# Slot-tile pairs of one batch spread between the quarters of the next, scatters at half the distance, and wide matmuls for two experts

## What was changed

Three things change. Of the 12 pairs of a batch, the first five come after its own quarters, and the other seven come between and after the next batch's quarters: one after the first, two after the second, one after the third, three after the fourth. Of batch 6, eight pairs come before the first quarter of the last batch and four right after it. The two buffers of split inputs now alternate along this new order (`LOOKS`). The gathers of a batch follow its last pair, and the routing of a batch waits for the gathers two batches back. The scatters are planned 1.5 us apart instead of 3 us. And a unit of a quarter, which held two tiles for one block of weights (an expert or half of the shared expert), now holds one tile for two blocks: its first products are 6 matmuls of 512 columns instead of 12 of 256. The pairs keep 12 of 256. The second products keep their number and size.

```diff
+def later_pairs(n, q):
+
+    if n == B - 1:
+        return (range(8, SLOT_PAIRS), (), (), ())[q]
+    return ((5,), (6, 7), (8,), range(9, SLOT_PAIRS))[q]
+
+
+def early_pairs(n):
+
+    return () if n == B - 1 else range(8 if n == B - 2 else 5)
+
+
+LOOKS = []
+for n in range(B):
+    for q in range(QS):
+        LOOKS.append((n, q))
+        LOOKS += [(n - 1, QS + u) for u in later_pairs(n, q)] if n else []
+    LOOKS += [(n, QS + u) for u in early_pairs(n)]
...
-SCATTER_APART = 3000
+SCATTER_APART = 1500
...
-    SHARE_FROM, SHARE_TO, PAIRS_TO, MIX_TO = 0.12, 0.5, 1.05, 1.2
+    SHARE_FROM, SHARE_TO, PAIRS_FROM, PAIRS_LONG, MIX_LONG = 0.12, 0.5, 0.72, 1.0, 0.15
...
-            ready = [("RO", n, r - 1)] if r else [("RT", n, QS - 1)]
+            ready = [("RO", n, r - 1)] if r else [("RT", n, QS - 1), ("GY", n - 2, TILES - 1), ("CM", n - 2, TILES - 1)]
...
+    def pair(n, u):
+        begin, step = at(n + 1) + T * PAIRS_FROM, T * PAIRS_LONG / SLOT_PAIRS
+        if n == B - 2:
+            begin, step = at(n + 2) - T * 0.25, T * 0.3 / SLOT_PAIRS
+        k = n * SLOT_PAIRS + u
+        due = begin + u * step
...
     def rest(n):
         for q in range(QS):
             quarter(n, q)
+            for u in later_pairs(n, q) if n else ():
+                pair(n - 1, u)
+        if n:
+            mix(n - 1)
         if n < B - 1:
             routing(n)
-            pairs(n)
+        for u in early_pairs(n):
+            pair(n, u)
...
+                if q == QS:
+                    work = [(t, bass.ds(columns[u // 2 % 3, u % 2 * QT + t], 2 * F), slice(t * 2 * F, (t + 1) * 2 * F))
+                            for t in range(QT)]
                 else:
-                    buf = q % 2
-                    if u == 0:
-                        b, v = release["CU", n, q, QT - 1]
-                        pe.wait_ge(freed[b], v)
-                own_banks(item)
-                for t in range(QT):
-                    cs = bass.ds(columns[u // 2 % 3, u % 2 * QT + t], 2 * F) if q == QS else slice(block_of(u) * 2 * F, (block_of(u) + 1) * 2 * F)
+                    work = [(u % QT, slice(first_block(u) * 2 * F, (first_block(u) + 2) * 2 * F), slice(0, 4 * F))]
+                for t, cs, to in work:
                     for k in range(KE):
                         for j, (x, w) in enumerate(((x2h, w13_hi), (x2h, w13_lo), (x2l, w13_hi))):
-                            last = mm(bank(item)[:, t * 2 * F:(t + 1) * 2 * F], x[:, buf, k, t * P:(t + 1) * P], w[:, k, cs],
+                            last = mm(bank(item)[:, to], x[:, buf, k, t * P:(t + 1) * P], w[:, k, cs],
                                       start=(k == 0 and j == 0), stop=(k == KE - 1 and j == 2))
```

More of the change, by code:

```diff
@@ L75, with look_of, last_unit @@
 DENSE_OPS = 19
-UNITS = QS * SHARED + SLOT_PAIRS
-LOOKS = QS + SLOT_PAIRS
 def quarter_units(n):
     return SHARED + EXPERTS if n == B - 1 else SHARED
+def later_pairs(n, q):
[10 more added lines that the diff above has]
+    LOOKS += [(n, QS + u) for u in early_pairs(n)]
+LOOK_NO = {look: y for y, look in enumerate(LOOKS)}
+UNITS = [(n, k, u) if k < QS else (n, QS, k - QS) for n, k in LOOKS for u in range(quarter_units(n) if k < QS else 1)]
+UNIT_NO = {unit: z for z, unit in enumerate(UNITS)}
+def look_of(n, q, u=0):
+    return LOOK_NO[n, q if q < QS else QS + u]
+def last_unit(look):
+    n, k = LOOKS[look]
+    return (n, k, quarter_units(n) - 1) if k < QS else (n, QS, k - QS)
 def step_parts(s):
@@ L333, in attention @@
             add("SP", ("SO", n, g, c), ISSUE, due + 4000, [("OE", n, g, c)], lands=6000)
[L335 to L338, removed]
     def look_end(y):
-        n, k = divmod(y, LOOKS)
-        return ("EU", n, k, quarter_units(n) - 1) if k < QS else ("EU", n, QS, k - QS)
+        if y < 0:
+            return []
+        n, k = LOOKS[y]
+        return [("EU",) + last_unit(y)] + ([("CG", n, k)] if k < QS else [])
     def expert(n, q, u, due, ready, last_of_bank=True):
-        z = n * UNITS + (q * quarter_units(n) + u if q < QS else QS * SHARED + u)
-        two = unit_at(z - 2)
+        z = UNIT_NO[n, q, u]
+        two = UNITS[z - 2] if z > 1 else ()
         free = [("ED",) + two] if z > 1 else []
@@ L382, in quarter @@
         add("POOL", ("CK", n, q), 1200, pre + 9000, [("CD", n, q)])
-        y = n * LOOKS + q
+        y = look_of(n, q)
         for i in range(QT):
@@ L412, in routing @@
                 spaced=(("SX", n, i - 1), SCATTER_APART))
[L414 to L430, removed]
+    def pair(n, u):
[4 more added lines that the diff above has]
+        due = begin + u * step
+        back = divmod(k - 2, SLOT_PAIRS)
+        y = look_of(n, QS, u)
+        add("SP", ("XL", n, u), ISSUE, due - 6000, [("SX", n, 2 * TILES - 1), ("XT",) + back], lands=3500)
+        add("PE", ("XT", n, u), 500, due - 2000, [("XL", n, u)] + look_end(y - 2), 1, FULL)
+        add("ACT", ("XH", n, u), 600, due - 2000, [("XT", n, u)])
+        add("DVE", ("XO", n, u), 690, due - 2000, [("XH", n, u)], frees=(("XT", n, u), None))
+        expert(n, QS, u, due, [("XO", n, u), ("RO", n, TILE_OP)])
+        add("ACT", ("YC", n, u), 600, due + 3500, [("ED", n, QS, u)] + ([("YS",) + divmod(k - 1, SLOT_PAIRS)] if k else []),
+            frees=(("ED", n, QS, u), None))
+        add("SP", ("YS", n, u), ISSUE, due + 3500, [("YC", n, u)], lands=3000)
@@ L431, in pairs, with mix @@
+    def mix(n):
+        begin = at(n + 1) + T * (PAIRS_FROM + PAIRS_LONG) if n < B - 2 else at(n + 2) + T * 0.1
         for t in range(TILES):
-            due = begin + (at(n + 1) + T * MIX_TO - begin) * t / TILES
+            due = begin + 8000 + T * MIX_LONG * t / TILES
             k = n * TILES + t
@@ L1122, in copy_hi @@
                 act.wait_ge(ct_full, k * QT + i + 1)
-                if n * LOOKS + q >= 2:
-                    act.wait_ge(eu_full, units_before(n * LOOKS + q - 1))
-                nc.scalar.copy(x2h[:, q % 2, :, i * P:(i + 1) * P], bank(("CT", n, q, i))[:, 0:KE * P].rearrange(
+                y = look_of(n, q)
+                if y >= 2:
+                    act.wait_ge(eu_full, UNIT_NO[last_unit(y - 2)] + 1)
+                nc.scalar.copy(x2h[:, y % 2, :, i * P:(i + 1) * P], bank(("CT", n, q, i))[:, 0:KE * P].rearrange(
                     "p (k s) -> p k s", k=KE)).then_inc(c_hi, 1)
@@ L1129, in slots_hi @@
                 act.wait_ge(xt_full, n * SLOT_PAIRS + u + 1)
-                act.wait_ge(eu_full, units_before(n * LOOKS + QS + u - 1))
-                nc.scalar.copy(x2h[:, u % 2, :, :], bank(("XT", n, u)).rearrange("p (k s) -> p k s", k=KE)).then_inc(xs_hi, 1)
+                y = look_of(n, QS, u)
+                act.wait_ge(eu_full, UNIT_NO[last_unit(y - 2)] + 1)
+                nc.scalar.copy(x2h[:, y % 2, :, :], bank(("XT", n, u)).rearrange("p (k s) -> p k s", k=KE)).then_inc(xs_hi, 1)
             def route_tanh(item, n, q):
@@ L1139, in expert_tanh @@
             def expert_tanh(item, n, q, u):
-                z = unit_no(n, q, u)
+                z = UNIT_NO[n, q, u]
                 act.wait_ge(eu_full, z + 1)
@@ L1156, in copy_slots @@
                 k = n * SLOT_PAIRS + u
-                act.wait_ge(ed_full, unit_no(n, QS, u) + 1)
+                act.wait_ge(ed_full, UNIT_NO[n, QS, u] + 1)
                 if k == 0:
@@ L1293, in low_x2 @@
                 nc.vector.tensor_tensor(
-                    x2l[:, q % 2, :, i * P:(i + 1) * P], bank(("CT", n, q, i))[:, 0:KE * P].rearrange(
+                    x2l[:, look_of(n, q) % 2, :, i * P:(i + 1) * P], bank(("CT", n, q, i))[:, 0:KE * P].rearrange(
                         "p (k s) -> p k s", k=KE),
-                    x2h[:, q % 2, :, i * P:(i + 1) * P], ALU.subtract).then_inc(freed[release[item][0]], 1)
+                    x2h[:, look_of(n, q) % 2, :, i * P:(i + 1) * P], ALU.subtract).then_inc(freed[release[item][0]], 1)
             def slots_low(item, n, u):
                 dve.wait_ge(xs_hi, n * SLOT_PAIRS + u + 1)
-                nc.vector.tensor_tensor(x2l[:, u % 2, :, :], bank(("XT", n, u)).rearrange("p (k s) -> p k s", k=KE),
-                                        x2h[:, u % 2, :, :], ALU.subtract).then_inc(freed[release[item][0]], 1)
+                nc.vector.tensor_tensor(x2l[:, look_of(n, QS, u) % 2, :, :], bank(("XT", n, u)).rearrange("p (k s) -> p k s", k=KE),
+                                        x2h[:, look_of(n, QS, u) % 2, :, :], ALU.subtract).then_inc(freed[release[item][0]], 1)
             def rank_op(r, v, n_v, to, ts):
@@ L1446, in routing @@
                 if r == TILE_OP and n >= 2:
-                    dve.wait_ge(eu_full, (n - 1) * UNITS)
+                    dve.wait_ge(eu_full, UNIT_NO[n - 2, QS, SLOT_PAIRS - 1] + 1)
                 op = choose_op(r, slice(0, TILES)) if r <= RANK_OP else slot_op(n, r) if r <= INDEX_OP else weight_op(n, r)
@@ L1468, in expert_product @@
                     dve.wait_ge(route, routed(n, (q + 1) * DENSE_OPS - 1))
-                    for t in range(QT):
```

(49 more changed lines are left out.)

7 lines of the change are left out of this document (1 added, 6 removed).

## What the kernel has to compute

```python
x = x + attention(layernorm(x))          # 16 heads, causal, a learned gate per key position
h = layernorm(x)
tidx, tw = moe_gate(h)                   # 2 of 8 experts per token, with weights
ew = zeros((T, E)).at[arange(T)[:, None], tidx].add(tw)
h13 = silu(einsum('td,efd->tef', h, w1)) * einsum('td,efd->tef', h, w3)
y = einsum('tef,edf,te->td', h13, w2, ew)
shared = silu(h @ shared_gate_w.T) * (h @ shared_up_w.T) @ shared_down_w.T
x = x + y + shared
```

## Where the time went without the edit

| | before |
|---|---|
| time, median of 3 runs | 2071.92 us (2066.32 to 2084.89) |
| profiled execution, its time | 2078.3 us |
| its span | 2076.2 us |
| mean granted TensorE clock | 0.894 |
| TensorE matmul busy | 1808.3 us, 87% of the span |
| TensorE weight loads busy (overlap matmuls) | 1128.9 us, 54% |
| VectorE busy | 1301.1 us, 63% |
| ScalarE busy | 1101.6 us, 53% |
| GpSimd busy | 767.4 us, 37% |
| DMA | 263.75 MB, mean 127 GB/s |

### One profiled run, no edit

How to read it: one execution, slowest core, us unless ns; L and a number is a source line. 1 busy time by engine, 2 the same in 40 slices (tenths; PEclk the granted TensorE clock), 3 DMA queues, 4 the chain that set the end, 5 groups by cost and what they waited for, 6 DMA issues and landing times.

```text
span 2076.2 us, 40824 instructions
## 1 busy us (share of the span) xinstructions
PE 1808.3 (87%) x13642; PEld 1128.9 (54%) x13642; DVE 1301.1 (63%) x2546; ACT 1101.6 (53%) x1822; POOL 767.4 (37%) x1110
## 2 busy tenths in 40 slices
PE   2499899989899898989999888899989788887988
PEld 1244346538454475545755375544755355544878
DVE  1377667765558646776658656586567656582656
ACT  1446645464556545565555645556555555555432
POOL 4512422251534416253262514435152523514060
PEclk8689789989699889999999899997999789898999
DMA  7645433444434435345454445444554344513230
GB/s 232 174 108 147 114 108 98 126 136 138 137 105 136 146 118 145 98 143 163 148 148 128 139 129 136 126 133 121 159 141 116 98 135 125 148 47 110 93 117 11
DMA packets 194886, 263.75 MB, mean 127 GB/s; under 512 B 19712, under 2 KB 129408, under 8 KB 194688
## 3 DMA queue, kind: packets, MB, share of 16 engines
q1 hardware_dynamic: 183936, 231.77, 38.7%
q0 software_dynamic: 10752, 29.37, 4.9%
HBM read 134.13 MB, written 126.35 MB: 125 GB/s over the span
## 4 chain that ended last, share of the span: by engine, by line
PE 57%; DMA 12%; issue 8%; ACT 7%; DVE 6%; POOL 6%; SPq 4%; another core or an unknown queue 0%; POOLq 0%; ACTq 0%; DVEq 0%
PE ps_all L1602 11%; PE ps_all L1694 11%; PE ps_all L1550 7%; PE ps_all L1582 6%; PE ps_all L1717 5%; PE ps_all L1534 4%; ACT probs L1108 4%; DMA qk_s<-ql 3%; DVE mx L1251 3%; PE ps_all L1610 2%; PE ps_all L1520 2%; DMA ys_s<-ysb 2%; POOL yab L993 2%; PE ps_all L1635 2%; PE ps_all L1657 2%
## 5 line engine op out<-in xcount | busy, mean ns | idle before, releaser
L1251 DVE TENSOR_REDUCE mx<-ps_all 128x2 f32<-128x1024 f32 (+2 forms) x640 | 621.5, 1004 | 166.9 <-PE ps_all L1550 80.6
L1108 ACT ACTIVATE probs<-ps_all 128x1024 f32<-128x1024 f32 x576 | 572.9, 1024 | 284.8 <-PE ps_all L1582 266.8
L1602 PE MATMUL ps_all<-probs,vaug 128*32 128x512 f32 (+3 forms) x3072 | 360.9, 568 | 39.8 <-POOL probs L955 28.4
L1550 PE MATMUL ps_all<-k_st,q_st 48*128 48x512 f32 (+3 forms) x1536 | 326.8, 451 | 64.7 <-ACT probs L1108 23.0
L955 POOL TENSOR_SCALAR_AFFINE_SELECT probs<-probs 128x512 f32<-128x512 f32 x256 | 161.4, 644 | 446.6 <-ACT probs L1108 444.2
L1582 PE MATMUL ps_all<-q_st,k_st 49*128 49x512 f32 (+3 forms) x1536 | 281.9, 422 | 45.2 <-ACT probs L1108 19.2
L1550 PEld LDWEIGHTS ps_all<-k_st,q_st 48*128 48x128 f32 x1536 | 169.0, 209 | 210.4 <-issue 100.1
L1582 PEld LDWEIGHTS ps_all<-q_st,k_st 49*128 49x128 f32 x1536 | 143.8, 204 | 197.3 <-issue 105.0
L1694 PE MATMUL ps_all<-w_hi,x2h 128*128 128x256 f32 (+1 forms) x720 | 216.4, 301 | 14.9 <-issue 5.7
L1694 PE MATMUL ps_all<-w_lo,x2h 128*128 128x256 f32 (+1 forms) x720 | 205.1, 285 | 0.0
L1694 PE MATMUL ps_all<-w_hi,x2l 128*128 128x256 f32 (+1 forms) x720 | 204.9, 285 | 0.0
(11 more groups left out here) (162 smaller groups left out, 2982.7 us busy)
## 6 DMA issues: line engine op xcount, KB each, us to landing
qk_s<-qh SPq DMA_DIRECT2D x128, 256.0 KB
q_st<-qk_s SPq DMA_DIRECT2D x128, 192.0 KB, 4.0
k_st<-qk_s SPq DMA_DIRECT2D x128, 192.0 KB, 4.4
xs<-xs_s SPq DMA_DIRECT2D x84, 256.0 KB, 3.0
ys_s<-ysb SPq DMA_DIRECT2D x84, 256.0 KB, 2.3
qk_s<-ql SPq DMA_DIRECT2D x64, 256.0 KB
o_s<-o_sb SPq DMA_DIRECT2D x64, 256.0 KB
xa<-in_x SPq DMA_DIRECT2D x32, 256.0 KB
```

The lines of the kernel that those rows point to most:

```text
L1108: nc.scalar.activation(to, of, ACT.Exp, scale=DH ** -0.5).then_inc(freed[release[item][0]], 1)
L1251: last = nc.vector.tensor_reduce(to[:, :, p, qt % QPC], both[:, :, at:at + keys], X_AXIS, ALU.max)
L1550: last = mm(bank(item, j)[:, to:to + keys], q_st[r, q_half(n, g, c), p, qt % QPC * P:(qt % QPC + 1) * P], k_st[r, k_half(n, g, kc), p, 0:k ...
L1602: last = mm(bank(first)[32 * h:32 * h + 32, q0 - c * CHUNK:], vaug[:, kt, g, h * VW:h * VW + 32], probs[:, s % 2, h, at:at + cols], start= ...
```

## On the chip

The kernel now needs 3.8% less time.

The changed kernel takes 1999.08 us (median of 10 runs, 1988.99 to 2014.83), the kernel before 2081.61 us (median of 10 runs, the three ahead of the prediction among them); the ratio of the two kernels is 0.9623 with a 95% interval of 0.9591 to 0.9655, and the plain ratio of the medians, 0.9604, lies inside it. That is 3.8% faster, about 78 us, where the prediction had 43.

What follows compares the result with a forecast made beforehand. The prediction took TensorE, badly fed between a batch's quarters and pairs, as the bound. It summed 16 us in the tail, 24 us in six earlier batches and 3 us for wide matmuls to 43 us: 2029 us, range 1985 to 2068.

Steps and rivals of the forecast that it cites:

- the hole between quarters and pairs: While a batch is routed and scattered, no expert matmul runs for 60 us and the clock falls to 0.89 and 0.77.
- the up to 24 us that closer scatters were to save: Scatters of a batch: planning them closer takes off up to 24 us (16 times 1.5 us).
- 24 us in the batches before the last: Six batches before batch 6: filling the hole wins 4 us each of about 10 us lost to the clock.
- 16 us in the tail: At the end, batch 6's pairs begin earlier, overlapping attention: 16 us won of 15.1 us idle and about 12 us clock loss.
- 3 us for wide matmuls: First products of the quarters: 576 fewer matmuls save 14 us at most, about 3 us on the path.
- The rival: Denser scatters on GpSimd hold back attention's causal masks: about 2110 us; chance of slower by over 1% 0.09.

## Afterwards

### Why the prediction was right about the sign and too small in size

**The main cause of the outcome.** TensorE is the engine that sets the time (57% of the chain that ended last before the change, 63% after it), and it waits and runs slowly while a batch is routed and scattered. Two parts of the change shorten that stretch, the closer scatters and the late pairs of the batch before that lie in it, and each is worth about 40 us: with the scatters put back to 3 us apart the kernel took 0.985 of the time before, 46 us more than the changed kernel; with the old order of the pairs put back it took 0.982, 42 us more. Either part without the other wins 32 to 37 us, and both at once 78. In the profiled execution the 82.2 us between the spans are 53.2 us of busy TensorE (1808.3 to 1755.1 us for nearly the same matmuls, the mean clock rising from 0.894 to 0.920) and 29.0 us of idle TensorE. That these two parts make the gain is shown. That they make it through the stretch is shown only in part: by an estimate from the clocks and the idle time, a little more than half of what the middle batches won lies in the stretches, and the rest between them, where the clock was 0.87 to 0.96 before and 0.96 to 1.00 after. What raised the clock there stays open.

**Right: the hole between quarters and pairs, and the clock.** The forecast held that 60 us without expert matmuls, at clocks of 0.77 to 0.89, were the place to win. In the batch that it read, the whole stretch was 94 us and became 22 us; with slow scatters it was 52 us, with the old order 82 us. Right too were the up to 24 us that closer scatters were to save: in batches 0 to 5 the 16 scatters take 18 to 24 us less, in batch 6 it is 6 us. A kernel that kept the spread and the dense scatters but did the late pairs ahead of the stretch took 1.013 of the time before, which agrees with the need to fill the stretch. That number is not pure, since in it gathers also met the scatters on GpSimd. That the missing expert matmuls themselves lower the clock is argued from the traces and not shown: matmuls without use, put into the stretch, raised the clock in five of seven batches (0.75 to 0.84 in one) and lowered it in two (0.76 to 0.69 in one), and the kernel got slower. That TensorE time in the stretch counts is shown: those matmuls, about 0.235 us each at the full clock, cost 0.28 to 0.35 us apiece, give or take 0.05 to 0.1.

**Mis-sized: 24 us in the batches before the last.** The forecast gave 4 us to each of six batches, of about 10 us that the clock cost in one stretch, since the pairs would leave other stretches emptier. From the first scatter of batch 0 to the first of batch 6 the time fell from 1457.0 to 1362.3 us, 94.7 us, of which 18.9 us come back behind the cut, partly as work that moved across it. The forecast left out that idle TensorE shrinks in these batches too, and that the hole was 94 us long, not the 60 us of the two slices that it read; and the clock between the stretches did not fall for want of pairs, it rose.

**Wrong: 16 us in the tail.** The forecast let the pairs of batch 6 run in TensorE time that attention leaves idle at the end. The kernel before with dense scatters for batch 6 alone took 1.002 of the time before (0.999 to 1.006, where 16 us would have made 0.992). All that follows its first scatter of batch 6 took 219.9 us, where it had taken 220.4 us: the pairs ran earlier, and the last exponent of attention came 80.9 us behind that scatter instead of 43.3, so the attention lost what the rest behind it saved. The new order adds nothing in the tail: the changed kernel with the old order for batch 6 alone took 0.957, no more than the changed one. The clock and the idle time behind the last routing did not improve in the changed kernel either (clocks 0.59 to 0.80, 15.6 us idle of 60). Idle time of TensorE was read as free time.

**Mis-sized: 3 us for wide matmuls.** The forecast took 0.132 us for a matmul of 256 columns, against an estimated 0.107 us of columns, for a cost of each start that half the matmuls would save. Started one behind the other, 256 columns take 0.115 us and 512 columns 0.235 us, so nothing is saved; with 256 columns put back the kernel took 0.959 of the time before, no more than the changed one.

**Luck in the number.** That the time fell into the range is in part luck. Of the 43 us of the sum, 19 us (tail and wide matmuls) are not found in the runs, and the batches in the middle gave some three times their 24 us.

**The rival had its sign wrong.** It let denser scatters hold back the causal masks. TensorE's waits for masks fell from 28.4 to 12.1 us; with slow scatters in the new order they were 30.0 us, with dense scatters in the old order 11.2 us. Spacing alone does not decide it: with the late pairs ahead of the stretch the scatters were dense and the waits 33.9 us. In these two kernels of the new order with long waits, gathers fall among the scatters on GpSimd, with the masks in the same queue, and about half of the waits lie at the scatters of batch 6. In the kernel before no gather does; there about 18 of the 28.4 us lie in the 20 us windows in which gathers run or have just ended.

### What to carry to other kernels

When the next stage can start only after all of a batch has been routed and scattered, keep independent matrix work of an earlier batch for that stretch, and shorten the stretch itself; here each was worth about 40 us of 2080. Don't price overlap by idle TensorE in a slice or by what lies behind a marker that the change itself moves: behind the last exponent a rest shrank by 38 us, and behind the first scatter of the last routed batch the time was the same (219.9 for 220.4 us). Moving work in one engine's queue also moves what follows from it: see which gathers, scatters and masks meet after the move.

### What the runs showed of the hardware that was not expected

A matmul of 512 columns that follows another took 0.235 us at the full clock, twice the 0.115 us of one of 256 columns, with one weight load instead of two; the second load cost nothing here. The Trainium skill's page "TensorE: Matmul & The Clock Gate" (Back-to-back issue gap) gives about 131 ns for a sustained 512-column matmul with its load, and about 216 ns for the isolated gap; the trace has 0.235 us here, and the measurement decides.

Added matmuls did not bring the full clock back: with one extra full-array matmul ahead of each score item the clock of the stretch went from 0.75 to 0.84 in one batch and from 0.76 to 0.69 in another, where TensorE was busy for 91.24 of 100 us instead of 66.94 of 86. The Trainium skill's page "TensorE: Matmul & The Clock Gate" (What's actually happening) says that the throttled state is the default and that activity releases it; the first of these two batches agrees with that, the second does not.
